# One idle product ahead of the product Wx Ww, and TensorE's rest moved in front of it

### What is the reference?

```python
x = x + 0.5 * ffn(layernorm(x), W1, W2, W3)    # gate = x W1', lin = x W3'; silu(gate) * lin; Hadamard; W2'
# in the mixing:
w = sigmoid((xn @ Wx) @ Ww + bw)               # the kernel makes Wx @ Ww once, then one product with xn
...
x = x + 0.5 * ffn(layernorm(x), W1, W2, W3)
```

### Which lines change?

The constant RESTS and the stop after block 0 go. In their place TensorE waits for the zeros, makes one product of zeros by zeros into the bank `gate[0]`, signals ScalarE, and waits until ScalarE has copied its zeros. The copy has the same size as before. After it all blocks of Wx Ww are made one behind the other. `gate[0]` is written anew by the transposes before anything reads it.

```diff
--- before.py
+++ after.py
@@ -211,7 +211,6 @@
     DQ = D // NQ
     QT = NB // NQ
     UP_ON_DVE = 4
-    RESTS = 1
     REST_COPIES = 7
     TRANSFORM_AT = {(3, 0): 0, (5, 0): 1, (6, 1): 2, (7, 1): 3}
     FLY_HI_AT = {(2, 0): 0, (4, 0): 1, (5, 1): 2, (6, 1): 3}
@@ -463,7 +462,6 @@
                                             start=(k == 0), stop=(k == KD - 1))
                     if k == KD - 1:
                         last.then_inc(wxw_done, 1)
-                return last
 
             def transposes(j, out, ready, signal):
                 pe.wait_ge(xn_ready, ready)
@@ -524,11 +522,11 @@
                                                 start=False, stop=(h == HT - 1))
                     last.then_inc(down_done, 1)
 
+            pe.wait_ge(rest_source, 1)
+            nc.tensor.matmul(gate[0][:, :], hid[:, 0, 0:P], hid[:, 0, :], start=True, stop=True).then_inc(rest_wanted, 1)
+            pe.wait_ge(rested, 1)
             for k in range(KD - 1):
-                last = small_product(k, range(KD))
-                if k < RESTS:
-                    last.then_inc(rest_wanted, 1)
-                    pe.wait_ge(rested, k + 1)
+                small_product(k, range(KD))
             small_product(KD - 1, (0, 1))
             pe.wait_ge(ident_loaded, 16)
             for j in range(TPC):
@@ -621,11 +619,10 @@
                 act.wait_ge(mix_loaded[n], 16)
                 nc.scalar.activation(mix_split[n][0], mix_raw[n], ACT.Copy).then_inc(mix_hi, 1)
 
-            for i in range(RESTS):
-                act.wait_ge(rest_source, 1)
-                act.wait_ge(rest_wanted, i + 1)
-                zeros = hid[:, 0, :].unsqueeze(1).to_broadcast([P, REST_COPIES, TC])
-                nc.scalar.activation(rest_out, zeros, ACT.Copy).then_inc(rested, 1)
+            act.wait_ge(rest_source, 1)
+            act.wait_ge(rest_wanted, 1)
+            zeros = hid[:, 0, :].unsqueeze(1).to_broadcast([P, REST_COPIES, TC])
+            nc.scalar.activation(rest_out, zeros, ACT.Copy).then_inc(rested, 1)
             up_high(0, (0,))
             for j in range(TPC):
                 transposed_high(nc, act, sh.xt(0), first_bank[j], j, transposed, j + 1).then_inc(xt_hi_ready, 1)
```

### Where does the old version spend its time?

How to read it: one execution, slowest core, us unless ns; L and a number is a source line. 1 busy time by engine, 2 the same in 40 slices (tenths; PEclk the granted TensorE clock), 3 DMA queues, 4 the chain that set the end, 5 groups by cost and what they waited for, 6 DMA issues and landing times.

```text
span 490.1 us, 6480 instructions; the slowest of 8 cores (488.0 to 490.1 us)
## 1 busy us (share of the span) xinstructions
PE 476.5 (97%) x2566; PEld 399.7 (82%) x2566; DVE 291.4 (59%) x460; ACT 167.2 (34%) x255; POOL 100.7 (21%) x43
## 2 busy tenths in 40 slices
PE   5799999999999999999999999999999999999997
PEld 2368888888888888888888888988898887899996
DVE  2469898987552524352443589986585106587563
ACT  1372264435711221132213412433213222665540
POOL 0000000000730123061235332000000003475740
PEclk9799999999999999999999999999999999999999
DMA  8995016152472112020062022000000024557821
GB/s 219 326 285 168 0 36 202 45 192 66 135 190 84 37 49 86 1 83 3 1 171 88 1 86 60 1 1 1 1 0 1 1 86 122 180 162 228 200 58 43
DMA packets 27437, 45.30 MB, mean 92 GB/s; under 512 B 1552, under 2 KB 16144, under 8 KB 27152
## 3 DMA queue, kind: packets, MB, share of 16 engines
q1 hardware_dynamic: 27408, 44.90, 30.7%
HBM read 39.13 MB, written 5.77 MB: 92 GB/s over the span
## 4 chain that ended last, share of the span: by engine, by line
PE 93%; DVE 3%; ACT 1%; issue 1%; DMA 1%; SPq 0%; DVEq 0%; ACTq 0%
PE mix_pj L1233 9%; PE ffn_gate L486 6%; PE ffn_down L521 6%; PE ffn_gate L487 6%; PE ffn_down L522 6%; PE ffn_lin L487 6%; PE ffn_down L523 6%; PE ffn_gate L488 6%; PE ffn_lin L488 6%; PE ffn_lin L486 6%; PE mix_row L1233 5%; PE ffn_down L462 4%; PE mix_lv L1309 3%; PE ffn_gate L950 2%; PE ffn_lin L950 2%; PE ffn_gate L951 2%
## 5 line engine op out<-in xcount | busy, mean ns | idle before, releaser
L724 DVE TENSOR_TENSOR x<-x,ffn_down 128x512 f32<-128x512 f32 x64 | 43.4, 686 | 28.2 <-PE ffn_down L523 28.2
L705 DVE TENSOR_TENSOR ffn_hid<-ffn_silu,ffn_lin 128x512 f32<-128x512 f32 x32 | 22.0, 686 | 59.8 <-PE ffn_lin L488 53.6
L1233 PE MATMUL mix_pj<-xt,mix_w 128*128 128x256 f32 (+1 forms) x336 | 55.4, 318 | 0.0
L1233 PEld LDWEIGHTS mix_pj<-xt,mix_w 128*128 128x128 f32 x336 | 46.9, 189 | 3.9
L684 DVE TENSOR_TENSOR early<-early 128x1024 f32<-128x1024 f32 x32 | 38.7, 1219 | 0.5
L435 POOL TENSOR_TENSOR wb<-raw,wb 128x1024 fp32r<-128x1024 f32 x4 | 11.2, 2811 | 130.7 <-ACT wb L567 130.7
L587 ACT ACTIVATE ffn_silu<-ffn_gate 128x512 f32<-128x512 f32 x32 | 18.9, 591 | 54.0 <-PE ffn_gate L488 53.9
L462 PE MATMUL ffn_down<-early 128*128 128x512 f32 x32 | 19.7, 778 | 9.0 <-ACT early L628 4.6
L1226 POOL TENSOR_TENSOR wb<-raw,wb 128x1024 fp32r<-128x1024 f32 x2 | 4.8, 2398 | 102.8 <-ACT wb L1527 102.8
L486 PE MATMUL ffn_gate<-xt,wb 128*128 128x512 f32 x64 | 25.0, 391 | 0.2 <-DVE xt L196 0.2
L486 PE MATMUL ffn_gate<-xt,ffn_wb 128*128 128x512 f32 x64 | 25.0, 390 | 0.0
(11 more groups left out here) (208 smaller groups left out, 1193.0 us busy)
## 6 DMA issues: line engine op xcount, KB each, us to landing
raw<-in_w1g SPq DMA_DIRECT2D x16, 512.0 KB, 5.2
raw<-in_w3g SPq DMA_DIRECT2D x16, 512.0 KB, 6.4
raw<-w2p SPq DMA_DIRECT2D x14, 512.0 KB, 6.1
early<-in_w2t SPq DMA_DIRECT2D x4, 1024.0 KB, 9.8
w2p<-ffn_wb_f SPq DMA_DIRECT2D x8, 384.0 KB, 5.9
early<-in_wxt SPq DMA_DIRECT2D x4, 256.0 KB, 6.8
early<-in_ww SPq DMA_DIRECT2D x4, 256.0 KB, 7.3
x<-in_x SPq DMA_DIRECT2D x4, 256.0 KB, 6.8
```

Source lines behind the costliest of these rows:

```text
L705: nc.vector.tensor_tensor(hid[:, h, :], silu[:, h, :], lin[h][:, :], ALU.mult).then_inc(hid_done, 1)
L724: nc.vector.tensor_tensor(xt, xt, down[t][:, :], ALU.add).then_inc(added, 1)
L1233: last = nc.tensor.matmul(psum, lhs[a][:, kk, lcols], rhs[e][:, kk, rcols], start=(i == 0), stop=(i == len(steps) - 1))
```

### What were the times without the change?

| what | value |
|---|---|
| median time of 3 runs | 492.36 us |
| the profiled execution's own time | 491.89 us |
| span of its slowest core (core 2) | 490.1 us |
| TensorE busy | 476.5 us, 97% |
| VectorE busy | 291.4 us, 59% |
| ScalarE busy | 167.2 us, 34% |
| 128x512 products of Wx Ww, records and busy time | 32, 19.7 us |
| idle time of TensorE before them | 9.0 us |

### What did the forecast say?

TensorE, busy 97% of the span, was taken as the bound. Wx Ww would end at 7.6 + 4.7 + 9.7 = 22.0 us, not 26.78; 4.4 us off the slowest core gives 488.0 us, 8 in 10 between 486.4 and 491.6.

### Did it help?

The kernel now needs 3.7% more time.

The changed kernel takes 509.92 us (median of 6 executions, 509.49 to 510.29), 1.0366 times the kernel before, 95% interval 1.0349 to 1.0383. The kernel before has the median 492.49 us over 6 executions, its first 3 and 3 more beside the changed kernel. Two of those took 510.83 and 522.86 us, and the ratio leaves them out as runs in a slower state, in which cores show a lowered granted clock, while all 6 executions of the changed kernel have such cores.

What follows compares the result with a forecast made beforehand.

Steps and rivals of the forecast that it cites:

- the moment of the first gate product sets the end: At the start: nothing hides behind TensorE, so a 2.07 us later gate start on core 2 gives a 2.1 us longer span.
- The size of that gain: Up to the transposes: Wx Ww done at 22.0 us instead of 26.78, 4.8 us earlier; 4.4 us taken off the slowest core.
- The idle product: Ahead of block 0: two slow records from zeros set by 1.40 us, ending at about 3.0; block 0 then begins at about 7.6.
- The slow stretch ahead of the full clock: From block 0's start: full clock comes 4.7 us later, as it did after 15.54; some 5.5 records are slow.
- the full clock, once it has come, stays: In Wx Ww after the slow records: the other 22.5 records ahead of the transposes take 0.43 us each, 9.7 us.
- The stated way to end slower: In Wx Ww: one short product fails to prime the clock, all 32 records run slowly, about 500 us; slower by over 0.2%: 0.14.

### Why was the prediction wrong?

The main cause first. The kernel became slower because the change lets TensorE's granted clock drop to 0.81 for 160 us on pairs of cores far more often. In the profile of the changed kernel the pair of cores 2 and 3 drops at 18.8 us, inside Wx Ww, and is back at 179; core 3 makes 192 records of products in 50 us where core 4 makes 223, and the two span 507.0 and 507.7 us where cores 4 to 7 span 486.5 to 487.0. Over all executions of the changed kernel 23 of 40 pairs dropped, 9 of 10 executions had at least one, and the slowest core is the time. Of the kernel before 10 of 88 pairs did, in 7 of 22 executions, in the three sets in which its cores' clocks were read. On one and the same chip it was 8 of 16 pairs against 4 of 32.

- **That TensorE bounds the kernel and the moment of the first gate product sets the end: right, while the clock stays.** In the one execution of the changed kernel in which no pair dropped, the gate products begin at 26.71 us and not 30.42, the slowest span is 486.8 and not 490.1 us, and the time is 488.63 us, against the predicted 488.0.
- **The size of that gain: nearly right.** Forecast were 4.8 us up to the transposes. The idle product takes 2.08 us (1.46 to 3.54), half a microsecond more than I took, so block 0 begins at 8.15 and not 7.6. The slow stretch ahead of the full clock was taken as 4.7 us (15.54 to 20.2); the kernel before has a mean granted clock of 0.90 over 20 to 22 us, behind 0.50, which puts the return at 20.4 and the stretch at 4.9 us, and in the undisturbed execution it was longer still. 3.7 us remain at the gate and 3.3 in the span.
- **That the full clock, once it has come, stays: this is the step that failed.** The sum took 0.43 us for every record after the first 5.5 and the old rate for all that follows. I asked only whether the clock would rise to full after the rest. It did, at 10.9 to 14.1 us. I did not ask whether the full rate would be kept, although the kernel before contains a stop of 4.62 us that has no use in its computation and that I read only as a cost. The sum had no term for 160 us at 0.81, which is worth 160 x (1 - 192/223) = 22 us by estimate, five times the forecast gain.
- **The stated way to end slower was another one.** It was that a single short product would not prime the clock and all of Wx Ww would run slowly, 500 us. No profile shows that; with four idle products, which did raise and lower the clock once, 11 of 16 pairs still dropped (514.36 us).

What the runs say of why the change does it:

- The data of Wx Ww have a part. The same products at the same moments on zeros: 1 of 20 pairs, 489.00 us, beside 8 of 16 of the changed kernel on the same chip (1 of 5 executions beside 3 of 4). That it is the current TensorE draws is an inference, as no run measures it, and the later use of Wx Ww in the mixing met zeros as well.
- It is not the idle product or the front rest by themselves. With them and with the rest of 4.6 us behind block 0 put back: 1 of 16 pairs, 496.18 us.
- It is not the missing break as such either. With the front rest stretched to 12 us, Wx Ww again in one piece from 15.7 us: 1 of 20 pairs, 496.00 us. By the time from which the long piece runs at full clock the counts are: 7.8 to 10.7 us, 7 of 24 (neither rest); 10.9 to 14.1, 23 of 40 (the change); 14.8 to 17.6, 11 of 16 (four idle products); 17.5 to 20.6, 10 of 88 (before); 19.1 to 21.8, 1 of 20 (a front rest of 12 us); 21.7 to 24.7, 1 of 16 (both rests). Four of these, with 7 of 24, 11 of 16, 1 of 20 and 1 of 16, ran on one chip, where the kernel before had 6 of 28. So among the kernels with a rest in front the piece had few drops when its full clock came at 19 us or later. It is no simple order, and it does not show that the stop of the kernel before protects: with that stop taken out and nothing put in its place the piece comes earliest of all, and 7 of 24 pairs dropped (506.09 us) beside 6 of 28 (512.38 us). The rate of the kernel before went from 6 of 28 to 0 of 28 between chips.
- Transfers seem to have a part. With the later loads held back, so that from 17 us on the products meet 0 GB/s in place of about 300: 1 of 20 pairs (501.20 us, all later loads) and 0 of 16 (499.52 us, all but the first gate weights). With only ScalarE's and VectorE's split of the first gate weights moved away and the transfers left: 6 of 24 and 511.69 us, on the chip of the 0 of 16, where the kernel before had 0 of 28. But both kernels without the transfers also pause TensorE behind the piece.

The Trainium skill, "TensorE: Matmul & The Clock Gate", Part 1, describes a peak-current limiter that takes a die to 13/16 of the clock (0.8125) within about 5 to 20 us of a third core of the die starting dense matmuls, and holds it while the load lasts; operands of zeros do not trip it.
Open: why the same piece was nearly free of drops (1 of 20) when it began 7.5 us later, with transfers still at 173 to 312 GB/s on the core looked at; whether the missing transfers or the pause made drops rare in the two kernels with held-back loads; why pairs dropped less often with the earliest piece of all than with the change; and what set off the drops outside the piece, at about 276 us on cores 0 and 1 of the changed kernel and at about 33 us in the kernel with the split moved. Of the 23 drops of the changed kernel only two are in a profile, one inside the piece (cores 2 and 3, 18.8 us) and one far behind it; with four idle products all four of the profiled execution lie inside. For the others, and for those of the kernel before, it is not known when they began.

### What carries over to other kernels?

Moving dense float32 products to another moment in the start of an eight-core kernel can cost far more than it saves, as it did here: look at the granted clock of every core, not of the slowest path alone, and count the cores at about 0.94 over several executions. Before a stop that seems useless is moved or taken out, price what the clock may do without it (here some 20 us whenever a pair drops) against what the stop costs (here 3 to 4 us). A good place for the piece has to be tried out, since 3 to 4 us decided between 11 of 16 and 1 of 20 pairs on one chip. Measure each place in many executions, and beside the kernel before on the same chip, as its own rate went from 0 of 28 to 6 of 28.

### What was not expected of the hardware?

- Beside 1.00 and 0.50 the granted clock has a third value in these traces, 0.81, that comes to two neighbouring cores together and stays for about 160 us. At 0.81 TensorE made 14% fewer records of the gate and lin stages per time (192 against 223 in 50 us), while the float32 records of Wx Ww came 0.53 us apart in place of 0.43, which is the whole 19%.
- A pair can lose more than one such stretch: without either rest an execution took 555.85 us, with cores 0 and 1 at a mean clock of 0.816 and spans of 554 us, beside cores 4 to 7 at 483 to 485 us. The kernel before did this too, with 563.14 us and cores 0 and 1 at 0.812 and 0.813. No profile shows whether these are several stretches or one long one.
- What TensorE's operands hold seems to change the kernel's time: zeros in the 32 records of Wx Ww, some 17 us of work, went with 1 of 20 pairs in place of 8 of 16.
